# Gated cross-attention and mixture of experts: another order of loads, banks and splits in the opening

### Which function is being tuned?

```python
def _L0_xattn_ref(query, key, value, w_q, b_q, w_k, b_k, w_v, b_v, w_o, b_o):
    q, k, v = proj(query, w_q, b_q), proj(key, w_k, b_k), proj(value, w_v, b_v)
    scores = jnp.einsum('bhqd,bhkd->bhqk', q, k) / jnp.sqrt(jnp.float32(D_K))
    attn = jax.nn.softmax(scores, axis=-1)
    out = jnp.einsum('bhqk,bhkd->bhqd', attn, v)
    return out.transpose(0, 2, 1, 3).reshape(B, -1, HEAD_NUM * D_K) @ w_o.T + b_o

x = x + jnp.tanh(g_xattn[0]) * _L0_xattn_ref(_layernorm(x, axis=-1), ctx_1024, ctx_1024, ...)
x = x + jnp.tanh(g_ffn[0]) * _L0_ffn_ref(_layernorm(x, axis=-1), ...)
```

### What does the change do?

The first query product goes to PSUM bank 7 with semaphores of its own, so that the ring holds only the second one ahead of the first step; the value rows of the second batch go to the bank of query 2 instead of query 3's. The key weights and the first x are loaded in four transfers each, the key products run quarter by quarter with the four column blocks inside, and the row statistics wait for one quarter of x at a time; the key bias is loaded behind x. VectorE scales the query bias sooner and makes the low parts of the third and fourth blocks of the query weights behind the key spreading, one block each. TensorE's waits for the keys and the value rows move from ahead of the first step to behind its first product. The output weights are loaded ahead of the next x, and ScalarE copies them ahead of the first step.

```diff
--- before.py
+++ after.py
@@ -109,7 +109,7 @@
         return not isinstance(g, int) or 0 <= g - u[2] < G
     uses = []
     for j, slot in enumerate(SLOTS):
-        uses += [u[:2] for place in slot for u in place if there(u) and not (isinstance(g, int) and g == -1 and u[0] != "q")]
+        uses += [u[:2] for place in slot for u in place if there(u) and not (isinstance(g, int) and g == -1 and u != ("q", 1, -1))]
         if isinstance(g, int) and g == 0 and j == 1:
             uses.append(("v", j))
     return uses
@@ -118,7 +118,7 @@
 CYCLE = [u[:2] for slot in SLOTS for place in slot for u in place]
 FIRST_HALF = CYCLE.index(("lt", 0))
 RING_BANK = {u: (i + (i >= FIRST_HALF)) % 2 for i, u in enumerate(CYCLE)}
-RING_BANK.update({("v", 1): 1})
+RING_BANK.update({("v", 1): RING_BANK["q", 2]})
 PER_CYCLE = [sum(RING_BANK[u] == b for u in CYCLE) for b in range(RING)]
 
 
@@ -324,7 +324,9 @@
             tab_cur = sb("tab_cur", [P, ST, 2], I32)
 
         const_done = sem("const_done")
-        w_loaded = {name: sem(f"{name}_loaded") for name in ("ctx", "wk", "wv", "wq", "wo")}
+        w_loaded = {name: sem(f"{name}_loaded") for name in ("ctx", "wv", "wq", "wo")}
+        keys_loaded = [sem(f"key_weights_loaded{i}") for i in range(DC)]
+        first_x_loaded = [sem(f"first_x_loaded{t}") for t in range(TPG)]
         bk_loaded = sem("bk_loaded")
         bv_loaded = sem("bv_loaded")
         gates_loaded = sem("gates_loaded")
@@ -340,6 +342,7 @@
         first_value_taken = sem("first_value_taken")
         first_rows_filled = sem("first_rows_filled")
         first_rows_split = sem("first_rows_split")
+        first_query_filled = sem("first_query_filled")
         kbd_h_ready = sem("kbd_h_ready")
         kbd_h_cleared = sem("kbd_h_cleared")
         kbd_l_ready = sem("kbd_l_ready")
@@ -471,7 +474,7 @@
             return [(i, min(P, n * STEP - i * P), main_start(u) + i * P, 1 if i < tiles - 1 else 1 + ST - tiles)
                     for i in range(tiles)]
 
-        KEY_BANK, VALUE_BANK, ROWS_BANK = (0, 1, 2, 3), 0, (4, 5, 6, 7)
+        KEY_BANK, VALUE_BANK, ROWS_BANK, QUERY_BANK = (0, 1, 2, 3), 0, (4, 5, 6, 7), 7
         k_high, k_low = oT_h[:, :, 0:BATCH * KEYS], oT_l[:, :, 0:BATCH * KEYS]
 
         def first_rows(t):
@@ -497,9 +500,11 @@
                 sp.dma_start(dst, src.rearrange("(c p) n -> p c n", p=P)).then_inc(w_loaded[name], 16)
 
             load_matrix("ctx", ctx_sb, ctxT)
-            load_matrix("wk", raw_w[1], wkT)
+            for i in range(DC):
+                sp.dma_start(raw_w[1][:, i, :], wkT[i * P:(i + 1) * P, :]).then_inc(keys_loaded[i], 16)
+            for t in range(TPG):
+                sp.dma_start(x_sb[:, t, :], x[t * P:(t + 1) * P, :]).then_inc(first_x_loaded[t], 16)
             sp.dma_start(bk_sb[:], bk).then_inc(bk_loaded, 16)
-            sp.dma_start(x_sb[:], rows_of(x, 0)).then_inc(x_loaded, 16)
             load_matrix("wq", raw_w[0], wqT)
             sp.dma_start(bq_sb[:], bq).then_inc(bq_loaded, 16)
             load_matrix("wv", raw_w[2], wvT)
@@ -551,8 +556,8 @@
                         sp.dma_start(xr[:], rows_of(x, g)).then_inc(xr_loaded, 16)
                     for t in range(2, TPG):
                         store_xn2(g - 1, t)
+            load_matrix("wo", raw_w[3], woT)
             load_x(1)
-            load_matrix("wo", raw_w[3], woT)
             for dst, src in ((bo_sb[:], bo), (rb_sb[:], rb)):
                 sp.dma_start(dst, src.broadcast_to(list(dst.shape))).then_inc(small_loaded, 16)
             sp.dma_start(xr[:], rows_of(x, 0)).then_inc(xr_loaded, 16)
@@ -803,9 +808,6 @@
                             use(w, g, kind, i)
                     if w.has(0):
                         exps(g, j, 1)
-                    if j == 2 and isinstance(g, int) and g == 0:
-                        act.wait_ge(w_loaded["wo"], 16)
-                        act.activation(wo_h[:], raw_w[3], ACT.Copy).then_inc(w_hi, 1)
 
             w = Work(-1)
             for t in range(TPG):
@@ -819,11 +821,14 @@
                 ins = act.activation(kbd_blocks(kbd_h, n), k_rows(k_high, n), ACT.Copy)
             ins.then_inc(kbd_h_ready, 1)
             act.wait_ge(bq_scaled, 1)
-            query_hi(w, 0)
+            act.wait_ge(first_query_filled, 1)
+            act.activation(qT_h[:, 0, :], psum[:, QUERY_BANK, :], ACT.Identity, bias=bq_sb[:, 0:1]).then_inc(q_hi, 1)
             act.wait_ge(gates_loaded, 16 * 2)
             act.activation(tgx[:], gates_in[:, 0:1], ACT.Tanh).then_inc(tanh_done, 1)
             act.activation(tgf[:], gates_in[:, 1:2], ACT.Tanh).then_inc(tanh_done, 1)
             query_hi(w, 1)
+            act.wait_ge(w_loaded["wo"], 16)
+            act.activation(wo_h[:], raw_w[3], ACT.Copy).then_inc(w_hi, 1)
             act.wait_ge(table_stored, 16)
             for g in range(LOOP[0]):
                 step(g)
@@ -948,12 +953,13 @@
                 return wbank(w.bank(*use))
 
             pe.wait_ge(w_loaded["ctx"], 16)
-            pe.wait_ge(w_loaded["wk"], 16)
-            for c in range(DC):
-                for i in range(DC):
+            for i in range(DC):
+                pe.wait_ge(keys_loaded[i], 16)
+                for c in range(DC):
                     ins = pe.matmul(psum[:, KEY_BANK[c], 0:BATCH * KEYS], raw_w[1][:, i, c * P:(c + 1) * P],
                                     ctx_sb[:, i, :], start=(i == 0), stop=(i == DC - 1))
-                ins.then_inc(keys_filled, 1)
+                    if i == DC - 1:
+                        ins.then_inc(keys_filled, 1)
             pe.wait_ge(const_done, 9)
 
             def values(dst, b):
@@ -972,13 +978,15 @@
                     ins = pe.transpose(dst[:, c * P:(c + 1) * P], xn[:, t % 2, c * P:(c + 1) * P], ident[:])
                 ins.then_inc(work_filled[w.bank("xT", t)], 1)
 
+            def query_product(dst, c):
+                cs = slice(c * P, (c + 1) * P)
+                return product(dst, [(wq_h[:, i, cs], wq_l[:, i, cs], xnT_h[:, i, :], xnT_l[:, i, :])
+                                     for i in range(DC)])
+
             def query(w, c):
-                if c == 0 and not (isinstance(w.g, int) and w.g == -1):
+                if c == 0:
                     await_drained(pe, w, "xT", TPG - 1)
-                dst = take(w, ("q", c))
-                cs = slice(c * P, (c + 1) * P)
-                product(dst, [(wq_h[:, i, cs], wq_l[:, i, cs], xnT_h[:, i, :], xnT_l[:, i, :])
-                              for i in range(DC)]).then_inc(work_filled[w.bank("q", c)], 1)
+                query_product(take(w, ("q", c)), c).then_inc(work_filled[w.bank("q", c)], 1)
 
             def scores(w, g, j):
                 if j == 0:
@@ -1076,7 +1084,13 @@
                     first, amid, after = SLOTS[j]
                     for u in first:
                         if w.has(u[2]):
+                            if j < 2 and isinstance(g, int) and g == 0:
+                                pe.wait_ge(wq_split, 3 + j)
                             use(w, g, *u)
+                    if j == 0 and isinstance(g, int) and g == 0:
+                        pe.wait_ge(first_value_taken, 1)
+                        pe.wait_ge(kbd_h_ready, 1)
+                        pe.wait_ge(kbd_l_ready, 1)
                     if j < 2 and w.has(1):
                         turn_probs(g - 1, NHALF - 2 + j)
                     if j >= 2 and w.has(0):
@@ -1103,13 +1117,10 @@
             pe.wait_ge(keys_split, 1)
             values(psum[:, VALUE_BANK, :], 0).then_inc(first_value_filled, 1)
             pe.wait_ge(first_rows_split, TPG)
-            for c in range(2):
-                pe.wait_ge(wq_split, c + 1)
-                query(w, c)
-            pe.wait_ge(wq_split, 3)
-            pe.wait_ge(first_value_taken, 1)
-            pe.wait_ge(kbd_h_ready, 1)
-            pe.wait_ge(kbd_l_ready, 1)
+            pe.wait_ge(wq_split, 1)
+            query_product(psum[:, QUERY_BANK, :], 0).then_inc(first_query_filled, 1)
+            pe.wait_ge(wq_split, 2)
+            query(w, 1)
             step(0)
             pe.wait_ge(wo_split, 1)
             for g in range(1, LOOP[0]):
@@ -1418,7 +1429,7 @@
 
             def x_stats(g, t):
                 if t == 0:
-                    dve.wait_ge(x_loaded, 16 * g + 16)
+                    dve.wait_ge(x_loaded, 16 * g)
                 row_stats(x_sb[:, t, :], t)
 
             def x_norm(t):
@@ -1649,7 +1660,8 @@
 
             w = Work(-1)
             for t in range(TPG):
-                x_stats(0, t)
+                dve.wait_ge(first_x_loaded[t], 16)
+                row_stats(x_sb[:, t, :], t)
             row_means(x_mv, 0, TPG)
             root_seed(x_mv, 0, TPG)
             for _ in range(3):
@@ -1670,20 +1682,22 @@
                 dve.tensor_tensor(xnT_l[:, :, t * P:(t + 1) * P],
                                   psum[:, ROWS_BANK[t], :].rearrange("p (c n) -> p c n", c=DC),
```

(12 more changed lines are left out.)

### What does the profiler show before the change?

The page is one execution under the profiler, slowest core; times in us unless marked ns, Lnnn a source line. Parts: engine busy times, 40 slices in busy tenths (PEclk is TensorE's granted clock), DMA queues, the critical chain, the costliest instruction groups (busy, mean ns, idle before and its releaser), DMA issues.

```text
span 1965.6 us, 31177 instructions
## 1 busy us (share of the span) xinstructions
PE 1843.8 (94%) x9682; PEld 1560.4 (79%) x9683; DVE 1224.5 (62%) x3244; ACT 1136.0 (58%) x2439; POOL 488.2 (25%) x351
## 2 busy tenths in 40 slices
PE   7899999997399999999999999999999999999996
PEld 5677777775297889889988988888888888998895
DVE  6578888866266554684486458665655556448643
ACT  4777777774165544674475457665655555448543
POOL 1432555553402030221032011311303031203301
PEclk8899999998599999999999999999999999999998
DMA  6022221112434351453255235544525252426512
GB/s 230 22 86 86 77 83 48 64 65 97 137 132 131 121 145 66 137 162 116 85 169 147 100 84 189 165 114 138 148 102 152 99 144 96 133 81 181 154 64 27
DMA packets 83990, 225.06 MB, mean 114 GB/s; under 512 B 12577, under 2 KB 13217, under 8 KB 83954
## 3 DMA queue, kind: packets, MB, share of 16 engines
q1 hardware_dynamic: 63042, 181.18, 26.2%
q0 software_dynamic: 20912, 43.42, 10.6%
HBM read 184.04 MB, written 40.52 MB: 114 GB/s over the span
## 4 chain that ended last, share of the span: by engine, by line
PE 81%; DVE 9%; issue 4%; ACT 2%; POOL 1%; DMA 1%; DVEq 0%; SPq 0%; POOLq 0%; ACTq 0%
PE banks L940 14%; PE banks L942 14%; PE banks L941 14%; PE banks L1251 10%; PE banks L1252 10%; PE banks L1253 10%; PE banks L1002 2%; PE banks L1205 2%; ACT prob L748 1%; PE banks L1237 1%; PE banks L1236 1%; PE banks L1014 1%; DVE stats L1385 1%; DVE nmax L1448 1%; POOL slot_table L634 1%
## 5 line engine op out<-in xcount | busy, mean ns | idle before, releaser
L1785 DVE TENSOR_TENSOR h_l<-h_f,h_h 128x768 fp32r<-128x768 f32 (+2 forms) x272 | 247.2, 911 | 548.9 <-ACT h_h L896 548.1
L895 ACT ACTIVATE h_f<-banks,b_cur 128x768 f32<-128x768 f32 (+2 forms) x272 | 235.5, 866 | 458.8 <-PE banks L942 458.4
L940 PE MATMUL banks<-xT_h,w_h 128*128 128x384 f32 (+4 forms) x1344 | 445.0, 331 | 8.5 <-issue 6.9
L942 PE MATMUL banks<-xT_h,w_l 128*128 128x384 f32 (+4 forms) x1344 | 443.6, 330 | 0.0
L941 PE MATMUL banks<-xT_l,w_h 128*128 128x384 f32 (+4 forms) x1344 | 443.1, 330 | 0.0
L704 POOL DMA_INDIRECT out_rows<-y_w,tab_cur x80 | 141.1, 1764 | 979.1 <-DVE y_w L1811 964.5
L1251 PE MATMUL banks<-w_h,h_h 128*128 128x512 f32 x896 | 354.9, 396 | 6.3 <-DVE h_l L1785 6.1
L1252 PE MATMUL banks<-w_l,h_h 128*128 128x512 f32 x896 | 351.1, 392 | 0.0
L1253 PE MATMUL banks<-w_h,h_l 128*128 128x512 f32 x896 | 349.9, 391 | 0.0
L940 PEld LDWEIGHTS banks<-xT_h,w_h 128*128 128x128 f32 x1344 | 254.4, 189 | 35.3 <-issue 8.7
L941 PEld LDWEIGHTS banks<-xT_l,w_h 128*128 128x128 f32 x1344 | 254.5, 189 | 16.9
(11 more groups left out here) (205 smaller groups left out, 2626.6 us busy)
## 6 DMA issues: line engine op xcount, KB each, us to landing
raw_w<-in_w SPq DMA_DIRECT2D x258, 512.0 KB, 4.1
out_rows<-x SPq DMA_DIRECT2D x33, 256.0 KB, 2.9
x_sb<-in_x SPq DMA_DIRECT2D x8, 1024.0 KB, 6.3
xr<-in_x SPq DMA_DIRECT2D x8, 1024.0 KB, 8.2
xn_rows<-xn SPq DMA_DIRECT2D x28, 256.0 KB, 2.1
b_sb<-in_b SPq DMA_DIRECT2D x16, 256.0 KB, 10.8
xg<-xn_rows,tab_next POOLq DMA_INDIRECT x85, 3.8
xn_rows<-x SPq DMA_DIRECT2D x5, 256.0 KB, 5.8
```

What stands on the lines that cost most here:

```text
L895: act.activation(h_f[:, u % 2, cols], h_filling(u)[:, cols], ACT.Gelu, bias=bias)
L940: pe.matmul(dst, ah, bh, start=(i == 0), stop=False)
L942: ins = pe.matmul(dst, al, bh, start=False, stop=(i == n - 1))
L1785: return dve.tensor_tensor(h_l[:, u % 2, cols], h_f[:, u % 2, cols], f32(h_h[:, u % 2, cols]), ALU.subtract)
```

### How fast was the old version?

| what | before |
| --- | --- |
| median of 3 runs | 1962.11 us (1960.97 to 1962.4) |
| the profiled execution: its own time, its span | 1967.3 us, 1965.6 us |
| TensorE (PE) busy | 1843.8 us, 94% of the span |
| VectorE (DVE) busy | 1224.5 us, 62% |
| ScalarE (ACT) busy | 1136.0 us, 58% |
| mean granted TensorE clock | 0.973 of full speed |
| chain that ended last | PE 81%, DVE 9%, issue 4%, ACT 2% |

### Faster or slower?

Run time stayed within half a per cent, down by 0.31%.

| what | before | after |
| --- | --- | --- |
| median of 15 runs | 1962.11 us (1959.47 to 1968.6) | 1957.37 us (1951.31 to 1959.2) |
| ratio after to before | | 0.9969, 95% interval 0.9962 to 0.9977 |
| the profiled execution: its own time, its span | 1967.3, 1965.6 us | 1956.03, 1954.3 us |
| mean granted TensorE clock of that execution | 0.973 | 0.978 |

The kernel is faster, by 4.7 us of the medians, or by the ratio 0.31% (6.1 us, interval 4.5 to 7.5). Forecast was 13.1 us on the median (1949 us, from a sum of 13.6). The two profiled executions differ by 11.3 us, far more than the medians. Two of the 48 executions of the kernel before that were timed beside the experiments took 3088 and 4338 us and enter no figure here.

What follows compares the result with a forecast made beforehand. The matrix engine bounds the kernel over the span, but the change acts only on the chain of waits in its first 60 us. Its terms sum to 13.6 us, nearly all reaching the end: 1949 us, range 1944 to 1955.

Steps and rivals of the forecast that it cites:

- 3.6 us of idle time: Opening, second query product: with a bank of its own it follows the first at once instead of idling; 3.6 us.
- the second value rows: Value rows of the second batch: 2.12 us wait for their bank and 5.40 us run against 3.66; 2.1 and 1.7 us.
- query products at the lower clock: 24 products from 28.55 to 37.0 us, restarting at 0.43 us each, cost 8.45 us where 5.5 would do; 3.0 us.
- The copy of the output weights: ScalarE's chain at 56.70 us: the copy moves to where ScalarE would wait for the third query; 1.8 us.
- The loads: Opening: quarter loads start key products sooner, row statistics run while x lands; limited to about 1.4 us.
- The other side: Steps after the opening: denser opening leaves TensorE at its lower clock, losing the gain and more, 1967 us; slower 0.02.

### Why the prediction missed

The forecast was 1949 us (1944 to 1955) from a sum of 13.6 us; measured were 1957.37 us, 4.7 us below before by the medians, 6.1 by the ratio 0.9969 (4.5 to 7.5). The direction was right, the size over twice too large.

**The main cause of the measured gain: the second query product no longer waits for the drain of the first.** In a second trace of the kernel before, of an execution near its median (1961.05 us), TensorE waits 3.62 us there and then runs 7 products at 0.43 us instead of 0.23. With the first query's own bank alone that wait is gone, the first score maximum (VectorE takes one in each slot) comes 4.9 us sooner than in that trace (33.04 against 37.94 us), and the kernel took 1958.99 us, 2.9 us less than before (0.8 to 4.9). This step of the prediction, 3.6 us of idle time, was right. VectorE's new order shortens the same wait: with the first query put back into the shared bank and the rest of the change kept, the wait was 2.04 us and the kernel took 1957.6 us, 5.1 us less than before (2.9 to 7.1). So it is the traces that single out the wait; the times alone don't separate the bank from the rest of the change.

**The step that failed most: the second value rows.** The prediction booked 3.8 us: 2.1 for the wait ahead of these products and 1.7 for their slow pace. The value rows do stand on the chain of work that ended last, in both traces of the kernel before, but a second chain, VectorE's list, was almost as long. With the wait in place (own bank alone) the third maximum starts 11.59 us behind the first, without it (the whole change) 11.35: 0.2 us of the 2.1 were to be had. At the fourth maximum nothing of it shows (16.00 and 15.99 us behind the first): GpSimd's first two normalisations lie 5.54 us apart either way, and TensorE only waits later, 2.11 and then 1.91 us in the one, 1.02 and 3.04 us in the other. In the changed kernel's timeline of VectorE the reciprocal that releases GpSimd at 43.30 us, and the third maximum behind it, follow the layer-norm chain of the next rows and the value drain:

```profile
38.68 1.00 DVE L1409 TENSOR_SCALAR ve<-x_mean_var 128x4 f32<-128x4 f32 x1
...
41.97 0.55 DVE L1428 TENSOR_SCALAR xn<-x_sb,x_mean_var,x_rstd 128x512 f32<-128x512 f32 x1
42.43 0.68 DVE L1386 TENSOR_TENSOR v_all<-banks,bv_sb 128x512 f32<-128x512 f32 x1
43.03 0.19 DVE L1467 RECIPROCAL rinv<-prob_sums 128x8 f32<-128x8 f32 x1
43.14 1.17 DVE L1459 TENSOR_REDUCE nmax<-banks 128x8 f32<-128x1024 f32 x1
```

The slow pace belonged to the profiled execution: in it the value rows took 5.40 us and the third maximum came 13.28 us behind the first; in the second trace of the same kernel they took 3.70 us and it came 11.58 us behind.

**The step priced from an unusual execution: query products at the lower clock.** 3.0 us were booked for the second and third query, because the profile before shows 13 products at 0.43 us behind the wait. That execution took 1967.3 us at a granted clock of 0.973, 5 us above its kernel's median; the table of before held both numbers. In the second trace (1961.05 us, 0.978) there are 7, and with the own bank about 1.3 us came of them: 4.9 less the 3.6 of the wait. Filling the waits of the kernel before with products kept every query product behind them at 0.23 us; in its trace the third step started 1.3 us sooner than in the second trace (135.28 and 136.61 us), and the kernel took 1962.47 us, its usual time, with an interval (2.9 us faster to 1.6 slower) in which 1.3 us can hide. The Trainium skill, "TensorE: Matmul & The Clock Gate", Part 1, says of the slow products at the start of a kernel that "it's run-variable": their number differs from one run of a kernel to the next. These traces show the same for a restart behind a wait, with 13 and 7.

**The copy of the output weights** was booked at its full 1.8 us. With the copy put back into the first step the maxima came 1.3 us later, counted from the first; the rest of it ran beside waits that exist anyway. The times show no difference (1955.95 us against 1957.37 for the changed kernel).

**The loads** were booked at 1.4 us; the first maximum moves 1.25 us between own bank alone (33.04) and the whole change (31.79), which holds the loads and VectorE's new order together. The size is about right for the two, but no run shows the loads by themselves: in the traces of the changed kernel and before, the first value rows start only 0.8 us sooner (17.75 and 18.53 us).

**The sum again,** between the near-median trace of before and that of after: 4.9 for the second query, 1.25 for loads and order, 0.2 for the value rows and 1.3 for the copy make 7.7 us, and the fifth maximum indeed starts 7.7 us sooner (61.71 and 53.98); at the third step 7.3 are left (136.61 and 129.35). Of what the prediction's sum had too much, 3.6 us are the value rows, 1.7 the clock and 0.5 the copy.

**Carried to the end?** Through the attention stage yes: the last maximum starts at 448.33 and 441.07 us, 7.26 us apart, which lies within the 4.5 to 7.5 us of the times. So no loss behind the attention stage has to be assumed: of the 10.8 us by which the first profiled executions of the two kernels differ through this stage, 3.5 were the slow opening of the one of before. From the last maximum to the end these two executions do lose 2.2 us again (1961.05 and 1956.03 us). What does that stays open: from the last maximum to the first expert product the eight traces of this case take 78.6 to 83.7 us, in no order that follows the change, so a difference of 2 us there can't be put down to it from single traces.

**The other side** that the prediction named, that a denser opening leaves TensorE at its lower clock in the steps that follow, did not come: the granted clock was 1.00 from 28 to 36 us after, 0.58 and 0.79 in the two traces of before; from 60 to 130 us it was 0.98 after and 0.94 and 0.98 before. Extra products in the first step's waits of the changed kernel changed nothing (1957.12 us).

### What carries over to other kernels?

Look first at how far the profiled execution lies from the median: where it is 5 us above, its slow products at the lower clock may be that execution's, and a second trace shows how many belong to the kernel. Before a wait is booked as a gain, follow the other engines' lists to the next place where they meet: here VectorE's list was only 0.2 us shorter than the chain with the 2.1 us wait, and the idle time only changed its place. And parts that shorten the same wait (a bank of its own, an earlier drain) don't add up: up to the third step the bank alone gained 4.9 us and the rest of the change alone 4.2 (131.76 and 132.43 against 136.61 us), both together 7.3.

### What did the runs show of the hardware?

The same kernel, with the same wait of 3.6 us at the same place, ran 13 products at half pace (0.43 us, the 1.2 GHz level) behind it in one execution and 7 in another, at a granted clock of 0.58 and 0.79 of full speed between 28 and 36 us. With products put into the wait no query product behind it ran at half pace. Over 46 executions of the kernel before, a mean granted clock of 0.972 to 0.974 went with 1966.1 to 1969.4 us and one of 0.977 to 0.979 with 1959.1 to 1964.4 us: a spread larger than the whole effect of this change.
